# A two-layer adapter kernel on one core: five places in place of four for the raw pieces of its weights, and one store moved to the end of the first stage

## The chip, the cores and the metric

The kernel runs on 1 core of one Trainium2 chip. Its time is device microseconds (us); less is better. The profile is of one execution, with times from its first to its last instruction.

## The reference

Two layers work on `x` (8 sequences of 512 rows, 2048 wide, float32), each with its input added:

```python
# layer 0: LoRA, an adapter chosen by each sequence's id, rank 16
Bx = jnp.einsum('bni,bri->bnr', x, B[adapter_ids])
x = x + jnp.einsum('bnr,bor->bno', Bx, A[adapter_ids])
# layer 1: a linear layer whose weights get 8 scaled integer matrices and an offset
W = weight + jnp.einsum('i,ijk->jk', scale * wscale, wq.astype(f32)) + jnp.dot(scale, wzp.astype(f32))
b = bias + jnp.einsum('i,ij->j', scale * bscale, bq.astype(f32)) + jnp.dot(scale, bzp.astype(f32))
x = x + jnp.einsum('bsi,oi->bso', x, W) + b
```

`weight` is 2048 x 2048, `wq` is 8 x 2048 x 2048 int32, `A` and `B` hold 64 adapters of 2048 x 16 and 16 x 2048.

## The kernel before

It computes x V plus a small product of rank 99, where V = W + 1 (the second layer with its own input). Products are taken in float16 parts: x and V are scaled by powers of two and split into a high and a low part, and three of the four products of parts are summed. What LoRA adds goes through T = x B, which is split into bfloat16 parts and transposed (`t_t`), and through G = A V, whose parts together with three rows of the bias stand in `g_st`.

V is built in 16 rows of 128 outputs. VectorE adds to a row of `weight` (1 MB, in `v_nat` or in `v_other`, a part of `half1`) 16 raw pieces of `wq` of 128 x 1024 int32 (512 KB), two for each of the 8 matrices, by one instruction each (line 985). A piece is loaded by SyncE into one of `WQ_SLOTS` places of `wq_sb`; SyncE waits until the piece that held the place is used (`wq_used`, line 407). In the same order SyncE issues the loads of `weight`: the next row of it goes out between a row's tenth and eleventh piece, once TensorE has turned the row whose place it takes, the one before (line 415). After its last piece a row is summed up by ScalarE (lines 673), gets its scale from VectorE, is scaled by ScalarE (line 689), turned by TensorE (line 1293), and split by ScalarE and VectorE (lines 680 and 965) into `vt`. GpSimd prepares the row's inverse scale and bias (lines 563 to 572), which TensorE spreads (line 1300).

The first stage (to about 389 us) builds rows 0 to 7 of V and has blocks 0 to 7 of x (128 rows each, 1 MB) loaded, scaled, turned and split. After each pair of V's rows TensorE computes 256 columns of G (line 1311) and the tiles of 8 blocks by 256 columns (line 1378), which take G and the bias from `g_st` (line 1387). The order of all this is one list, `first_steps`, sorted by numbers that count raw pieces: each engine goes through it and does its own part. A's split parts (`a_first`, in `half1`) are needed by G in this stage, and again after the main stage; for that they are stored once to `a_dram` (step `a_out`, line 784). At the end of the stage eight blocks' parts of x are stored too (steps `keep`, lines 728 and 730). The main stage (389 to 970 us) builds rows 8 to 15 between the tiles of the 24 other blocks, also through `wq_sb`; last come the tiles of the other half of the outputs from the kept parts of x, the greater part by Strassen's scheme, in which a raw place holds parts of x.

The buffer `x_low` (4 KB of each partition) belongs to a way of turning blocks of x by DMA. `BY_DMA`, the list of blocks that go that way, is empty.

Of the kernel before, what the change touches and what calls it, by code (L numbers as in the profile page):

```python
# [19 lines left out]
def build_program(nc, x, ids, scale, wq, wscale, bq, bscale, zp, lora_a, lora_b, weight, bias, out):  # L20
# [8 lines left out]
    P = 128  # L29
# [4 lines left out]
    KB = D // P  # L34
# [6 lines left out]
    PIECES = D // PIECE * ADAPTERS  # L41
    WQ_SLOTS = 4
    GROUP = 4
# [28 lines left out]
    with ctx:  # L72
# [54 lines left out]
        junk = xf[:, 3].bitcast(BF16)  # L127
        x_high = xf[:].rearrange("p n c -> p (n c)").bitcast(F16)[:, 0:D]

        def tiles_first(v):  # L130
            return v.rearrange("p (k c) -> p k c", k=KB)

        g_st = sb("g_st", [STACK, OUTS], BF16)
# [5 lines left out]
        diag = sb("diag", [P, P], F32)  # L139
        x_low = sb("x_low", [P, D], F16)  # L140
        t_lo = sb("t_lo", [P, RANK], F32)
# [50 lines left out]
        x_abs, x_scale, x_scaled = map(sem, ("x_abs", "x_scale", "x_scaled"))  # L192
        x_lo_ok = sem("x_lo_ok")
        xt_in = [sem("xt_in0"), sem("xt_in1")]
        tr_done, hi_done, tr_free = map(sem, ("tr_done", "hi_done", "tr_free"))
# [31 lines left out]
        B_STEPS = ((2, "b_abs"), (3.5, "b_scale"), (4, "b_turn"), (8.5, "b_lo"), (9, "b_out"), (11.5, "b_load"))  # L227
        A_STEPS = ((3, "a_abs"), (3.5, "a_sum"), (6, "a_scale"), (6.5, "a_spread"), (8, "a_scaled"), (10, "a_hi"), (14, "a_lo"), (15.5, "a_out"))
        X_STEPS = ((0, "x_abs"), (1.8, "x_scale"), (2.25, "x_scaled"), (3.69, "x_turn"), (6.75, "x_lo"))
# [41 lines left out]
        MAIN_N0 = STEPS * FIRST  # L271
        BY_DMA = ()
        ROW_SLOTS = SLOTS // ROWS
# [9 lines left out]

        def early(j):

            return j - 1 in BY_DMA and j >= 2

        def x_steps(j):

            if not 1 <= j < MAIN:  # L290
                return []
            late = 2 * (j - 1)
            if j not in BY_DMA:
                return [(late, 0.1, "x_abs"), (late, 6.5, "x_pow2"), (late, 7, "x_scaled")]
            if early(j):
                return [(late - 1, 11.5, "x_abs"), (late, 0.5, "x_pow2"), (late, 1, "x_high"), (late, 5, "x_low")]
            return [(late, 0.1, "x_abs"), (late, 6.5, "x_pow2"), (late, 7, "x_high"), (late, 11, "x_low")]

        main_steps = [[] for _ in range(SLOTS)]
        for j in range(MAIN):  # L300
            for slot, at, kind in x_steps(j):
                main_steps[slot].append((at, kind, j))
            main_steps[2 * j].append((0.2, "t_parts", j))
            main_steps[2 * j].append((8.5, "tt", j))
            if j + 1 < MAIN and j + 1 not in BY_DMA:
                for m, at in enumerate(X_TURN_AT):
                    main_steps[2 * j + 1].append((at, "x_turn", (j + 1, m)))
# [17 lines left out]
        def x_landed(eng, j):  # L325

            if j in BY_DMA:
                eng.wait_ge(xt_in[j % 2], 32 * sum(n % 2 == j % 2 for n in BY_DMA if n <= j))
            elif j == 0:
                eng.wait_ge(tr_free, TR_BANKS + SETUP_GROUPS)  # L330
            else:
                eng.wait_ge(tr_free, TR_BANKS + main_group["x_turn", (j, GROUPS - 1)] + 1)
# [66 lines left out]
        def _(sp):  # L399
            AHEAD = 10  # L400

            def load_wq(r, pieces):
                for n in pieces:
                    a, h = n // 2, n % 2
                    if not (isinstance(r, int) and r * PIECES + n < WQ_SLOTS):
                        sp.wait_ge(wq_used, r * PIECES + n - WQ_SLOTS + 1)
                    sp.dma_start(wq_sb[:, n % WQ_SLOTS, :],
                                 wq_v[a, bass.ds(r, 1), :, h * PIECE:(h + 1) * PIECE].rearrange(
                                     "r p i -> (r p) i")).then_inc(wq_in[n % WQ_SLOTS], 16)

# [16 lines left out]
            for slot, steps in enumerate(main_steps):  # L427
                for _, kind, i in steps:
                    if kind == "terms":
                        r, n = i  # L430
                        ahead = r * PIECES + n + WQ_SLOTS
                        if ahead < 2 * ROWS * PIECES:
                            load_wq(ahead // PIECES, (ahead % PIECES,))
                    elif kind == "v_turn" and i[1] == GROUPS - 1 and i[0] + 1 < 2 * ROWS:
                        load_weight(i[0] + 1, v_nat[:], main_group[kind, i] + 1)
                    elif kind == "x_low":
                        sp.wait_ge(x_lo_ok, sum(n <= i for n in BY_DMA))
                        sp.wait_ge(tile_done, MAIN_N0 + 2 * (i - 2) + 3)
                        sp.wait_ge(kept[i % 2], 32 * (1 + i // 2))
                        for part, own in enumerate((x_high, x_low[:])):  # L440
                            sp.dma_start_transpose(out=xt[:, i % 2, part], in_=own).then_inc(xt_in[i % 2], 16)
                        if i + 1 < MAIN:
                            sp.dma_start(x_nat[:], x_v[FIRST + i + 1]).then_inc(x_in, 16)
            sp.wait_ge(wq_used, 2 * ROWS * PIECES)
# [215 lines left out]
        def _(act):  # L660
# [165 lines left out]

            def x_to_high(j):

                turned = [n for n in BY_DMA if n < j]
                act.wait_ge(x_scale, FIRST + j + 1)  # L830
                if turned:
                    x_landed(act, turned[-1])
                act.activation(tiles_first(x_high), x_nat[:].rearrange("p (c k) -> p k c", k=KB), ACT.Copy,
                               scale=x_sc[:, j % PER_BATCH, 0:1]).then_inc(x_scaled, 1)

            def main():
                act.wait_ge(g_first_out, 16 * G_STORES * STEPS)
                for slot, steps in enumerate(main_steps):
# [3 lines left out]
                    for _, kind, i in steps:  # L842
                        if kind == "x_abs":
                            x_abs_sums(FIRST + i)
                        elif kind == "x_scaled":
                            x_to_scale(FIRST + i, i % PER_BATCH)
                        elif kind == "x_high":
                            x_to_high(i)
                        elif kind == "tt":
                            act.wait_ge(kept[i % 2], 32 * (1 + i // 2))  # L850
                            tt_copy(FIRST + i, i % 2)
                            act.wait_ge(tt_ok, FIRST + i + 1)
                            keep(slice(FIRST + i, FIRST + i + 1), xt[:, i % 2], i % 2, kept[i % 2])
                        elif kind == "x_turn":
                            j, m = i
                            g = main_group[kind, i]
                            if m == 0:
                                act.wait_ge(kept[j % 2], 32 * (1 + j // 2))
                            x_hi(xt[:, j % 2], m, g, g % TR_BANKS)
                            if m == GROUPS - 1 and j + 1 < MAIN:  # L860
                                load_x(FIRST + j + 1)
                        elif kind == "v_abs":
                            v_abs_sums(i, v_nat[:])
                        elif kind == "v_scaled":
                            v_to_scale(i, v_nat[:])
                        elif kind == "v_turn":
                            r, m = i
                            g = main_group[kind, i]
                            v_hi(1, r, m, g, g % TR_BANKS)
                        elif kind == "v_rows":  # L870
                            v_rows(i)
# [78 lines left out]
        def _(dve):  # L950
# [25 lines left out]
            def v_terms(r, pieces, v=v_nat[:]):  # L976
                for n in pieces:
                    a, h = n // 2, n % 2
                    if n == 0:
                        dve.wait_ge(w_in, 16 * (r + 1))  # L980
                    dve.wait_ge(wq_in[n % WQ_SLOTS], 16 * (r * (PIECES // WQ_SLOTS) + n // WQ_SLOTS + 1))
                    if n >= 2:
                        dve.wait_ge(wq_used, r * PIECES + n - 1)
                    dst = v[:, h * PIECE:(h + 1) * PIECE]
                    dve.scalar_tensor_tensor(dst, wq_sb[:, n % WQ_SLOTS, :], coef[:, 0, a:a + 1], dst,  # L985
                                             ALU.mult, ALU.add).then_inc(wq_used, 1)
# [143 lines left out]

            def x_to_low(j):
                dve.wait_ge(x_scaled, FIRST + j + 1)
                dve.scalar_tensor_tensor(tiles_first(x_low[:]), x_nat[:].rearrange("p (c k) -> p k c", k=KB),
                                         x_sc[:, j % PER_BATCH, 0:1], tiles_first(x_high), ALU.mult,
                                         ALU.subtract).then_inc(x_lo_ok, 1)

            def main():
                for steps in main_steps:
                    for _, kind, i in steps:
# [3 lines left out]
                        elif kind == "x_pow2":  # L1143
                            x_pow2(FIRST + i, i % PER_BATCH)
                        elif kind == "x_low":
                            x_to_low(i)
                        elif kind == "x_turn":
# [383 lines left out]
```

## Time and profile before

| | |
|---|---|
| median of 3 runs | 1634.39 us (1630.55 to 1634.57) |
| the profiled execution | 1627.36 us, span 1625.7 us |
| TensorE busy | 1487.9 us (92%) |
| VectorE busy | 968.2 us (60%) |
| ScalarE, GpSimd busy | 529.0 us (33%), 371.1 us (23%) |
| moved by DMA | 301.12 MB, mean 185 GB/s |
| mean granted clock of TensorE | 0.973 |

The profiled execution is one run of its own, so its time stands beside the median and needn't be it. Busy shares are means over stages with different limits. PE is TensorE's matmuls, PEld its weight loads, DVE is VectorE, ACT ScalarE, POOL GpSimd, SP SyncE; a "q" behind a name is the engine's sequencer, which issues DMAs.

### The profile page before, as it was taken

What the parts mean: (1) busy time and instruction counts of PE and PEld (TensorE: products, weight loads), DVE (VectorE), ACT (ScalarE), POOL (GpSimd) and SP (SyncE); (2) the same over time, 40 slices, a digit from 0 to 9 for tenths busy, and PEclk for the clock granted to TensorE, in tenths of its full rate; (3) what the DMA queues carried; (4) which work ended last, traced back from release to release, by engine and by line L of the source; (5) the groups of instructions that cost most, each with busy time, mean ns of one, the idle gap of its engine ahead of it and who ended that gap; (6) DMA issues with size and microseconds to landing.
All of it is one profiled execution on the core that took longest, in us unless ns stands there. A gap on an engine that the chain in (4) does not pass through costs nothing.

```text
span 1625.7 us, 22735 instructions
## 1 busy us (share of the span) xinstructions
PE 1487.9 (92%) x8946; PEld 842.4 (52%) x8946; DVE 968.2 (60%) x1578; ACT 529.0 (33%) x832; POOL 371.1 (23%) x539
## 2 busy tenths in 40 slices
PE   1336888999999999999999999999999999999996
PEld 0335777887555555555555554444444444444442
DVE  2787677713554646454545548957655666666650
ACT  1565432223435343434434331222222222222220
POOL 2024363542112111111211111111212122212111
PEclk9858999999999999999999999999999999999998
DMA  8887789974676758585766742312222222323210
GB/s 258 289 319 268 278 304 331 304 288 165 221 265 225 244 209 290 194 291 187 275 215 236 259 166 77 132 52 92 84 86 91 79 84 81 99 96 99 89 62 26
DMA packets 91434, 301.12 MB, mean 185 GB/s; under 512 B 19657, under 2 KB 23195, under 8 KB 80192
## 3 DMA queue, kind: packets, MB, share of 16 engines
q1 hardware_dynamic: 60272, 188.00, 34.5%
q10 hardware_dynamic: 14768, 70.13, 11.7%
q0 software_dynamic: 16288, 41.55, 7.2%
q8 instruction: 70, 1.15, 0.3%
q14 instruction: 36, 0.29, 0.1%
HBM read 226.05 MB, written 73.18 MB: 184 GB/s over the span
## 4 chain that ended last, share of the span: by engine, by line
PE 78%; DMA 9%; DVE 5%; issue 3%; ACT 3%; POOL 1%; DVEq 1%; POOLq 0%; ACTq 0%
PE acc L1394 32%; PE tr L1459 18%; PE acc L1459 13%; DMA wq_sb<-in_wq 5%; PE acc L1378 5%; PE tr L1293 4%; PE g_ps L1311 2%; DVE v_nat L985 1%; ACT xf L673 1%; PE misc L1320 1%; DVE half L985 1%; DMA half<-in_lora_a 1%; PE tr L1465 1%; DMA g_st<-bias_stack 1%; PE acc L1399 1%
## 5 line engine op out<-in xcount | busy, mean ns | idle before, releaser
L1394 PE MATMUL acc<-vt,xt 128*128 128x512 f16 x2304 | 524.3, 379 | 0.0
L1394 PEld LDWEIGHTS acc<-vt,xt 128*128 128x128 f16 x2304 | 222.4, 98 | 233.5
L985 DVE SCALAR_TENSOR_TENSOR v_nat<-wq_sb,coef,v_nat 128x1024 f32<-128x1024 int32 x192 | 239.6, 1282 | 11.4 <-DMA wq_sb<-in_wq 11.0
L536 POOL TENSOR_TENSOR out_sb<-out_sb,v_inv 128x512 f32<-128x512 f32 (+1 forms) x88 | 91.1, 1036 | 626.1 <-ACT out_sb L738 626.0
L965 DVE TENSOR_TENSOR xt<-tr,xt 128x512 f16<-128x512 f32 x104 | 71.0, 690 | 172.2 <-ACT xt L680 172.2
L637 POOL TENSOR_TENSOR xt<-xt,v_inv 128x512 f32<-128x512 f32 x56 | 70.7, 1262 | 396.2 <-ACT xt L908 395.6
L1459 PE MATMUL tr<-vt,wq_sb 128*128 128x512 f16 x672 | 149.6, 379 | 0.8 <-issue 0.8
L1459 PE MATMUL acc<-half,wq_sb 128*128 128x512 f16 x672 | 149.6, 379 | 0.0
L1378 PE MATMUL acc<-vt,half 128*128 128x256 f16 x1152 | 129.3, 273 | 1.4 <-ACT out_sb L738 1.4
L1378 PEld LDWEIGHTS acc<-vt,half 128*128 128x128 f16 x1152 | 112.0, 98 | 15.6 <-ACT out_sb L738 2.2
L738 ACT ACTIVATE out_sb<-acc,x_sc 128x512 f32<-128x512 f32 (+1 forms) x80 | 47.9, 600 | 206.6 <-PE acc L1399 124.7
L1459 PEld LDWEIGHTS tr<-vt,wq_sb 128*128 128x128 f16 x672 | 65.6, 98 | 80.5 <-issue 1.3
L1459 PEld LDWEIGHTS acc<-half,wq_sb 128*128 128x128 f16 x672 | 65.7, 98 | 79.4
L985 DVE SCALAR_TENSOR_TENSOR half<-wq_sb,coef,half 128x1024 f32<-128x1024 int32 x64 | 83.8, 1338 | 26.4 <-DMA wq_sb<-in_wq 26.2
L680 ACT ACTIVATE xt<-tr 128x512 f16<-128x512 f32 x104 | 60.5, 593 | 99.2 <-PE tr L1293 99.2
L1293 PE MATMUL tr<-ident,x_nat 128*128 128x128 f32 x464 | 71.1, 284 | 18.4 <-ACT x_nat L717 18.4
L1293 PEld LDWEIGHTS tr<-ident,x_nat 128*128 128x128 f32 x464 | 69.4, 193 | 32.4 <-ACT x_nat L717 18.8
L1394 PE MATMUL acc<-half,xt 128*128 128x512 f16 x384 | 84.2, 379 | 0.0
L1243 DVE TENSOR_TENSOR xf<-xf 128x512 f32<-128x512 f32 x56 | 83.9, 1538 | 0.0
L717 ACT ACTIVATE x_nat<-x_nat,x_sc 128x2048 f32<-128x2048 f32 x29 | 58.0, 2001 | 61.4 <-DVE x_sc L961 61.4
L1459 PE MATMUL acc<-vt,x_nat 128*128 128x512 f16 x336 | 74.8, 379 | 0.0
L1459 PE MATMUL tr<-vt,x_nat 128*128 128x512 f16 x336 | 74.8, 379 | 0.0
(193 smaller groups left out, 1826.6 us busy)
## 6 DMA issues: line engine op xcount, KB each, us to landing
wq_sb<-in_wq SPq DMA_DIRECT2D x256, 512.0 KB, 5.8
x_nat<-in_x ACTq DMA_DIRECT2D x29, 1024.0 KB, 6.8
xt_parts<-xt ACTq DMA_DIRECT2D x26, 1024.0 KB
wq_sb<-xt_parts SPq DMA_DIRECT2D x42, 512.0 KB, 4.2
out<-out_sb POOLq DMA_DIRECT2D x56, 256.0 KB, 3.0
out<-xt POOLq DMA_DIRECT2D x56, 256.0 KB, 3.1
v_nat<-in_weight SPq DMA_DIRECT2D x12, 1024.0 KB, 6.0
v_nat<-xt_parts SPq DMA_DIRECT2D x14, 512.0 KB, 4.0
```

The lines of the kernel that those rows point to most:

```text
L536: pool.tensor_tensor(own, own, v_inv[:, cols], ALU.mult).then_inc(out_ready, 1)
L637: pool.tensor_tensor(own, own, v_inv[:, cols], ALU.mult).then_inc(pair_mult, 1)
L680: act.activation(dst, group_view(tr[bank]), ACT.Copy).then_inc(hi_done, 1)
L717: act.activation(place, place, ACT.Copy, scale=x_sc[:, scale_slot, 0:1]).then_inc(x_scaled, 1)
L738: act.activation(out_sb[:, parity, 0:size], acc[parity][:, 0:size], ACT.Copy, scale=inv).then_inc(acc_free, 1)
L965: dve.tensor_tensor(dst, group_view(tr[bank]), part_hi, ALU.subtract).then_inc(tr_free, 1)
L985: dve.scalar_tensor_tensor(dst, wq_sb[:, n % WQ_SLOTS, :], coef[:, 0, a:a + 1], dst, ALU.mult, ALU.add).then_inc(wq_used, 1)
L1243: dve.tensor_tensor(f_tile(2 + j), f_tile(2 + j), f_tile(j), ALU.subtract).then_inc(prep_step, 1)
L1293: last = pe.transpose(tr[bank][:, i * P:(i + 1) * P], by_tile[:, m * GROUP + i, :], ident[:])
L1378: pe.matmul(bank, xt_first[q][:, px, k, :], vt0[:, pv, k, step * GP:(step + 1) * GP], start=(k == 0 and s == 0), stop=False)
L1394: pe.matmul(bank[:], xt[:, slot, px, k, :], vt[half][:, pv, k, col:col + TILE], start=(k == 0 and s == 0), stop=False)
L1459: last = pe.matmul(bank[:], x_part[:, px, k, :], v_part(pv, k), start=(start and k == 0 and s == 0), stop=False, skip_group_check=True)
```

## The change

`WQ_SLOTS` becomes 5. A piece's place was its number in the row modulo 4; it is now its number counted over all rows modulo 5, since 16 is no multiple of 5, and the semaphores' counts follow. The step `a_out` goes from 15.5 to 129.5 in `A_STEPS`. `x_low`, `x_high` and every branch for `BY_DMA` go; a fifth place takes the 4 KB of each partition that `x_low` had.

```diff
-    WQ_SLOTS = 4
+    WQ_SLOTS = 5
...
-        x_low = sb("x_low", [P, D], F16)
...
-        A_STEPS = ((3, "a_abs"), (3.5, "a_sum"), (6, "a_scale"), (6.5, "a_spread"), (8, "a_scaled"), (10, "a_hi"), (14, "a_lo"), (15.5, "a_out"))
+        A_STEPS = ((3, "a_abs"), (3.5, "a_sum"), (6, "a_scale"), (6.5, "a_spread"), (8, "a_scaled"), (10, "a_hi"), (14, "a_lo"), (129.5, "a_out"))
...
                     if not (isinstance(r, int) and r * PIECES + n < WQ_SLOTS):
                         sp.wait_ge(wq_used, r * PIECES + n - WQ_SLOTS + 1)
-                    sp.dma_start(wq_sb[:, n % WQ_SLOTS, :],
+                    slot = (r * PIECES + n) % WQ_SLOTS
+                    sp.dma_start(wq_sb[:, slot, :],
                                  wq_v[a, bass.ds(r, 1), :, h * PIECE:(h + 1) * PIECE].rearrange(
-                                     "r p i -> (r p) i")).then_inc(wq_in[n % WQ_SLOTS], 16)
+                                     "r p i -> (r p) i")).then_inc(wq_in[slot], 16)
...
-                    dve.wait_ge(wq_in[n % WQ_SLOTS], 16 * (r * (PIECES // WQ_SLOTS) + n // WQ_SLOTS + 1))
+                    used, slot = divmod(r * PIECES + n, WQ_SLOTS)
+                    dve.wait_ge(wq_in[slot], 16 * (used + 1))
```

SyncE's queue at the program's start, before; `wq_sb` are the raw places, and `[waits wq_used]` marks pieces that wait for a place:

```order
L415 DMA v_nat<-in_weight 128x2048
L407 DMA wq_sb<-in_wq 128x1024 x4
L407 DMA wq_sb<-in_wq 128x1024 [waits wq_used] x6
L415 DMA half<-in_weight 128x2048
L407 DMA wq_sb<-in_wq 128x1024 [waits wq_used] x16
L415 DMA v_nat<-in_weight 128x2048 [waits tr_done]
```

The same place in the changed kernel:

```order
L395 DMA v_nat<-in_weight 128x2048
L387 DMA wq_sb<-in_wq 128x1024 x5
L387 DMA wq_sb<-in_wq 128x1024 [waits wq_used] x5
L395 DMA half<-in_weight 128x2048
L387 DMA wq_sb<-in_wq 128x1024 [waits wq_used] x16
L395 DMA v_nat<-in_weight 128x2048 [waits tr_done]
```

Five pieces go out without a wait where four did; the loads of `weight` keep their places among the pieces, and what a waiting piece waits for is one piece further back. At the end of the first stage 27 pieces stand between two loads of `weight` where 26 did.

ScalarE's queue where A's parts were stored, before (`a_parts` is `a_dram`):

```order
L666 DMA x_nat<-in_x 128x2048
L673 ACTIVATE xf,sums<-half 128x1024 x2
L784 DMA a_parts<-half 128x4096
L673 ACTIVATE xf,sums<-v_nat,c 128x1024 x2
L717 ACTIVATE half<-half,x_sc 128x2048
```

ScalarE's queue in the changed kernel, behind the sums of V's row 7:

```order
L710 ACTIVATE out_sb<-acc,x_sc 128x256 x4
L645 ACTIVATE xf,sums<-half,c 128x1024 x2
L756 DMA a_parts<-half 128x4096
L700 DMA xt_parts<-xt 128x4096
L702 DMA t_stack<-t_t 99x128
L710 ACTIVATE out_sb<-acc,x_sc 128x256
L661 ACTIVATE half<-half,v_sc 128x2048
```

The store has gone from between the sums of x's block 1 and of V's row 0 to just ahead of the first of the eight stores of x's parts; around it nothing else moved.

## Rows read from the trace of the kernel before

**Rows 1.** The engines by stretches: busy us and instructions of each, clock, DMA share, GB/s

```profile
0.00:66.00 66.00, 15.27 (x68) 14.27 (x68) 31.47 (x56) 17.94 (x21) 10.57 (x26) 1.00 0.81 256
66.00:80.00 14.00, 4.68 (x48) 4.21 (x48) 9.32 (x19) 9.46 (x15) 1.93 (x6) 0.63 0.97 344
80.00:120.00 40.00, 14.82 (x150) 13.60 (x150) 35.31 (x62) 27.03 (x40) 9.48 (x21) 0.54 0.90 325
195.00:323.00 128.00, 116.33 (x1011) 101.74 (x1010) 101.46 (x120) 36.04 (x61) 65.09 (x99) 0.97 0.89 310
323.00:355.00 32.00, 28.65 (x259) 25.22 (x258) 6.00 (x16) 8.69 (x15) 16.42 (x34) 1.00 0.99 364
355.00:389.00 34.00, 34.00 (x337) 30.68 (x335) 4.45 (x10) 9.01 (x16) 8.13 (x14) 1.00 0.25 85
389.00:970.00 581.00, 577.35 (x3590) 313.07 (x3587) 307.00 (x662) 242.51 (x365) 96.12 (x123) 1.00 0.68 235
```

**Rows 2.** The chain of waits, 60 to 125 us: start, us, what

```profile
66.49 11.60 DMA wq_sb<-in_wq
```

**Rows 3.** Who VectorE waited for, 66 to 120 us: total, times, longest

```profile
DVE half L985 <- DMA wq_sb<-in_wq: 6.9, 5, 2.4
```

**Rows 4.** The same, 195 to 323 us

```profile
DVE half L985 <- DMA wq_sb<-in_wq: 15.9, 14, 3.3
DVE v_nat L985 <- DMA wq_sb<-in_wq: 7.3, 6, 2.5
```

**Rows 5.** Who TensorE waited for, 171 to 389 us

```profile
PE tr L1293 <- ACT v_nat L689: 8.9, 3, 4.9
...
PE g_ps L1300 <- POOL b_three L572: 2.9, 2, 1.5
PE tr L1293 <- ACT half L689: 2.3, 2, 1.7
```

**Rows 6.** TensorE's timeline at the turns of rows 2 and 4 of V

```profile
170.98 3.68 PE L1293 MATMUL tr<-ident,v_nat 128*128 128x128 f32 x16 [4.87 <-ACT v_nat L689]
...
239.47 3.18 PE L1293 MATMUL tr<-ident,v_nat 128*128 128x128 f32 x16 [2.51 <-ACT v_nat L689]
```

**Rows 7.** The chain of waits over the first 400 us

```profile
22.06 13.04 DMA half<-in_lora_a
...
126.46 7.39 DMA bt<-b_parts
...
159.45 6.75 DMA x_nat<-in_x
...
305.61 5.34 PE acc L1378 x48
...
346.73 6.67 DMA g_st<-xf
```

**Rows 8.** DMA issues of the first 400 us: KB each, median us to landing

```profile
a_parts<-half ACTq DMA_DIRECT2D x1, 1024.0 KB, 10.7
```

**Rows 9.** VectorE's timeline, raw pieces: start, us, what, idle time before

```profile
74.38 1.28 DVE L985 SCALAR_TENSOR_TENSOR half<-wq_sb,coef,half 128x1024 f32<-128x1024 int32 x1 [1.64 <-DMA wq_sb<-in_wq]
78.11 1.28 DVE L985 SCALAR_TENSOR_TENSOR half<-wq_sb,coef,half 128x1024 f32<-128x1024 int32 x1 [2.45 <-DMA wq_sb<-in_wq]
...
251.79 1.28 DVE L985 SCALAR_TENSOR_TENSOR half<-wq_sb,coef,half 128x1024 f32<-128x1024 int32 x1 [3.32 <-DMA wq_sb<-in_wq]
```

**Rows 10.** Who VectorE waited for, 120 to 171 us

```profile
DVE xf L1038 <- PE g_ps L1311: 3.8, 1, 3.8
...
DVE v_nat L985 <- DMA wq_sb<-in_wq: 3.6, 2, 2.9
```

**Rows 11.** The instructions of the places wq_sb, 195 to 323 us

```profile
L407 SPq DMA_DIRECT2D wq_sb<-in_wq x65: 327/328/432, 195.1 to 322.9; - x65
...
DMA to landing us min/median/max: 3.7/5.9/9.9
```

**Rows 12.** SyncE's timeline at a load of weights

```profile
242.68 0.33 SPq L415 DMA_DIRECT2D v_nat<-in_weight  x1
```

More of the change, by code:

```diff
@@ L127, in build_program @@
         junk = xf[:, 3].bitcast(BF16)
-        x_high = xf[:].rearrange("p n c -> p (n c)").bitcast(F16)[:, 0:D]
-        def tiles_first(v):
-            return v.rearrange("p (k c) -> p k c", k=KB)
         g_st = sb("g_st", [STACK, OUTS], BF16)
@@ L192, in build_program @@
         x_abs, x_scale, x_scaled = map(sem, ("x_abs", "x_scale", "x_scaled"))
-        x_lo_ok = sem("x_lo_ok")
-        xt_in = [sem("xt_in0"), sem("xt_in1")]
         tr_done, hi_done, tr_free = map(sem, ("tr_done", "hi_done", "tr_free"))
@@ L271, in build_program @@
         MAIN_N0 = STEPS * FIRST
-        BY_DMA = ()
         ROW_SLOTS = SLOTS // ROWS
@@ L282, in row_slot @@
             return max(0, ROW_SLOTS * i + at)
-        def early(j):
-            return j - 1 in BY_DMA and j >= 2
         def x_steps(j):
-            if not 1 <= j < MAIN:
-                return []
             late = 2 * (j - 1)
[L293 to L297, printed above, removed]
+            return [(late, 0.1, "x_abs"), (late, 6.5, "x_pow2"), (late, 7, "x_scaled")] if 1 <= j < MAIN else []
         main_steps = [[] for _ in range(SLOTS)]
@@ L304, in build_program @@
             main_steps[2 * j].append((8.5, "tt", j))
-            if j + 1 < MAIN and j + 1 not in BY_DMA:
+            if j + 1 < MAIN:
                 for m, at in enumerate(X_TURN_AT):
@@ L325, in x_landed @@
         def x_landed(eng, j):
-            if j in BY_DMA:
-                eng.wait_ge(xt_in[j % 2], 32 * sum(n % 2 == j % 2 for n in BY_DMA if n <= j))
-            elif j == 0:
+            if j == 0:
                 eng.wait_ge(tr_free, TR_BANKS + SETUP_GROUPS)
@@ L435, in _ @@
                         load_weight(i[0] + 1, v_nat[:], main_group[kind, i] + 1)
[L436 to L443, printed above, removed]
             sp.wait_ge(wq_used, 2 * ROWS * PIECES)
@@ L825, in _ @@
             act.wait_ge(a_out, 16)
[L827 to L834, printed above, removed]
             def main():
@@ L846, in main @@
                             x_to_scale(FIRST + i, i % PER_BATCH)
-                        elif kind == "x_high":
-                            x_to_high(i)
                         elif kind == "tt":
@@ L984, in v_terms @@
                     dst = v[:, h * PIECE:(h + 1) * PIECE]
-                    dve.scalar_tensor_tensor(dst, wq_sb[:, n % WQ_SLOTS, :], coef[:, 0, a:a + 1], dst,
+                    dve.scalar_tensor_tensor(dst, wq_sb[:, slot, :], coef[:, 0, a:a + 1], dst,
                                              ALU.mult, ALU.add).then_inc(wq_used, 1)
@@ L1128, in _ @@
                     g_parts(i, g_ps[:, 0:GP], g_f, g_rest, [g_p[:, n] for n in range(3)])
[L1131 to L1135, printed above, removed]
             def main():
@@ L1144, in main @@
                             x_pow2(FIRST + i, i % PER_BATCH)
-                        elif kind == "x_low":
-                            x_to_low(i)
                         elif kind == "x_turn":
```

## The prediction

> **What bounds the kernel now.** I read the engines' busy time by stretches first [rows 1]. From 389 to 970 us TensorE is busy 577.35 of 581 us at granted clock 1.00, and the part after it is products too: there only less TensorE work would shorten the run, and the change takes none away. Before that stands the first stage, where V's rows 0 to 7 are built, with DMA share 0.97 from 66 to 80 us, 0.90 from 80 to 120 and 0.89 from 195 to 323. TensorE is busy in only 14.82 us of the 40 from 80 to 120, but in 116.33 of the 128 from 195 to 323. So the stage has two halves: an early one in which VectorE and the loads lead, and a later one in which TensorE nearly fills its time with tiles.
>
> Next the chain of waits through the early half [rows 2]. Between 66 and 107 us it runs again and again through transfers of raw pieces, each starting when a place came free, the longest from 66.49 us for 11.60 us. VectorE's waits in that stretch [rows 3] are 6.9 us at 5 pieces, and there is little other idle time in it: from 66 to 120 us it is busy 9.32 + 35.31 = 44.6 of 54 us [rows 1], and what is left beside those waits are the short steps between small instructions. From 195 to 323 us it waits 15.9 + 7.3 = 23.2 us for pieces, 14 + 6 times [rows 4].
>
> What TensorE waits for in the later half decides how much of that reaches the end [rows 5]: turning a row of V after ScalarE has scaled it, 8.9 us in 3 waits and 2.3 in 2, and 2.9 us in 2 waits for GpSimd's part of a row's scale. The longest, 4.87 us, ends at 170.98 us [rows 6], and the chain comes to it through x's load of 6.75 us [rows 7], for which ScalarE stood still before it scaled that row, so it isn't V's. What is V's is 8.9 - 4.9 + 2.3 + 2.9 = 9.2 us.
>
> **The change, part by part.** The sum is made against the profiled execution, 1627.4 us (span 1625.7); the median of the three runs is 1634.4, 7.0 us above it, and I carry the difference over unchanged.
>
> *A's store leaves its place at 67 us.* It moves 1 MB = 1.05e6 bytes and took 10.7 us to land [rows 8]. In the stretch in which it ran the engines moved 344 GB/s at share 0.97, full, so it takes 1.05/0.344 = 3.0 us of them. In just that stretch lie the 11.60 us transfer and two of VectorE's waits: 1.64 and 2.45 us [rows 9]. Without the store the pieces land up to 3.0 us earlier. The bounds are 0 (something else fills the gap) and 4.1; I take **-3.0**, since the store's bytes are in the same full queue as the piece that VectorE waits for.
>
> *A's store arrives at 320 to 330 us,* ahead of eight stores of x's parts, and the fifth place lets one more piece of row 8 be loaded there. Together 1.57 MB in a stretch with share 0.99 and 364 GB/s: 4.3 us more transfer. Neither is waited for before the main stage, and from about 355 us on the engines had little to do. What can suffer is the load of the bias and G rows, 6.67 us [rows 7], for which TensorE waits before it closes two tiles. It already runs beside these stores, which make it as slow as they can by sharing, so more of the same behind it adds little. Bounds 0 and 4.3; I take **+0.5**. ScalarE's own issue of the store costs about what another such issue does, under half a microsecond, and lies under the wait for the row's scale.
>
> *A fifth place at the start.* One more piece goes out ahead of x's first blocks and of the LoRA rows. The chain starts with the last part of A's load, 13.04 us [rows 7]; behind it come ScalarE's absolute values and TensorE's sums of A, and everything after them shifts with it. One piece is 0.524 MB; at 344 GB/s it takes 1.5 us, at the 256 GB/s of the first 66 us 2.0 us. Bounds 0 (it fits ahead of the LoRA load) and 2.0; I take **+1.5**.
>
> *A fifth place from 80 to 120 us.* The waits left are 6.9 - 4.1 = 2.8 us. The engines have room for some: 325 GB/s at 0.90, against 344/0.97 = 355 GB/s when full, so 40 us of traffic fit in 36.6. Bounds 0 and 2.8; **-2.0**, about two thirds, since a tenth of room in 40 us is 3.4 us and part of it falls where nobody waits. From 120 to 171 us I count nothing: VectorE's waits for pieces there are mostly 3.6 us at two pieces, ahead of a wait of 3.8 us for TensorE [rows 10]; what is saved there is waited away. Behind it TensorE stands still for x's load.
>
> *A fifth place after 171 us.* Room first: 310 GB/s at share 0.89 is 348 GB/s when full, so the traffic of 128 us would fit in 114, 14 us less. The places are the limit as far as four pieces in 5.9 us (the median to landing [rows 11]) are 4 x 0.524/5.9 = 355 GB/s, while a piece that goes alone lands in 3.7. A fifth piece in flight is asked for about one piece earlier (65 pieces in 128 us, 2.0 us each [rows 11]), and most of the waits are shorter than that. But not all are waits for a place: SyncE issues a row's eleventh piece only after the next row of `weight`, and that waits until TensorE has turned the row before: once it goes out at 242.68 us [rows 12], and VectorE waits 3.32 us before the piece at 251.79 [rows 9]. Rows 2 to 6 of V all stand so. Those waits are tied to TensorE and a place does not shorten them. So each row's scale comes earlier by the waits of its own second half and of the next row's first four pieces, some 2 to 3.5 us a row, and is pinned again behind the turn. Carried through rows 3 to 6, TensorE gets back some 2.4 of the 2.51 us before it turns row 4 [rows 6], less before row 3, most of what precedes rows 5 and 6, and about half of GpSimd's 2.9: together some 6 of the 9.2 us. Bounds 0 and 9.2; **-6.0**. Row 7 gains more, but in TensorE's order five tiles stand between the turns of rows 6 and 7, and they take it five times 5.3 us [rows 7], which covers that.
>
> A rule from the Trainium skill speaks against the fifth place, and the sum goes without it. The row first: a piece alone lands in 3.7 us, the shortest of 195 to 323 us. The Trainium skill (DMA: Bandwidth & Descriptors, Anatomy of one DMA) fits 2.0 us plus the bytes at 436 GB/s, estimated 3.2 us for a piece. By that rule four places give a piece 3 x 1.28 = 3.8 us of VectorE's work [rows 9] as cover, which is enough, and the waits would come from shared engines alone; the sum would then lose its -2.0 and -6.0. The page's fit is for GpSimd's queue, and the median of 5.9 us in the row is what VectorE really meets, so I keep the row and make the other case a rival.
>
> *The unused buffer and its branches* issued nothing, so their cost is 0, and no cover is needed. The main stage gets the fifth place too, but TensorE idles only 3.7 us in 581 there [rows 1]: nothing to gain, and a piece that comes earlier stands in nobody's way at a share of 0.68.
>
> Sum: -3.0 + 0.5 + 1.5 - 2.0 - 6.0 = **-9.0 us**, 1618.4 for the profiled execution, **1625.4 us** for the median.
>
> **Rivals.**
> *The engines are as good as full* and a fifth piece only waits longer in the queue: share 0.89 to 0.90 speaks for it, 355 against 310 GB/s against it. Then the -2.0 and the -6.0 drop out: -3.0 + 0.5 + 1.5 = -1.0, 1633.4 us. The page's rule above leads to this case too.
> *The queue grows for everybody (slower).* Five pieces in flight instead of four make the other queues' loads wait a quarter longer, and these are on the chain and have no second place: A's load 13.04 us, the B parts' 7.39, x's 6.75, the G rows' 6.67 [rows 7], 33.9 us in all, a quarter of which is 8.5. With A's 3.0 us gained and no wait of VectorE shortened: +5.5, 1639.9 us. It decides once these four together grow by more than 3.0 us plus whatever VectorE wins, and shows as slower from 7.9 us on. Against it: the engines have 10% of room, so the growth should be well below a quarter.
> *All waits go.* 4.1 + 2.8 + 9.2 = 16.1 us, with nothing lost at the ends: 1618.3 us. The tie to the turned row speaks against it.
>
> **How the numbers follow.** The forecast (gain 4.9 to 13 us, 1621 to 1629.5) gets 0.60, the full engines 0.22, the growing queue 0.07, all waits gone 0.11. A measurement of this kernel tells about 0.3%, 4.9 us, from no change. Faster by more: 0.60 + 0.11, less 0.03 of the forecast for its lower edge, 0.68. Slower: 0.07, the growing queue. Same: 0.22 + 0.03 = 0.25. The range has to reach from the last rival (1618) over the second (1633.4) with a little for the spread of runs: 1618 to 1635; the growing queue and the outermost gains stay out.
>
> **What would show it.** VectorE's waits for pieces from 66 to 80 us gone or under 1 us; from 195 to 323 us down from 23 to about 12, with those at each row's eleventh piece left; the DMA share there above 0.92; A's load landing 1 to 2 us later; TensorE's waits for scaled rows of V under 3 us after 171 us; its first product of the main stage at about 380 us, where it was 389, and all later work moved by the same. Wrong it is if the median time to landing grows from 5.9 to 7 us or more with VectorE's waits unchanged (the second rival), if the loads on the chain grow by as much (the third), or if rows of V come earlier and the first main product doesn't, because TensorE's own order holds it.

## The result, and the profile after

The changed kernel takes 1621.24 us, median of 4 runs (1620.34 to 1623.07); the kernel before took 1632.85 beside it (4 runs, 1630.55 to 1634.57). The ratio is 0.9936, with an interval of 0.9919 to 0.9952: faster by 0.64%, where 1625.4 us had been forecast. A second measurement of both, each against a common run of the kernel before, gave 1622.12 us for the change, ratio 0.9939 [0.9926, 0.9951].

The engines by stretches in the changed kernel, columns as in [rows 1]:

```profile
66.00:80.00 14.00, 5.93 (x56) 5.47 (x55) 13.24 (x25) 9.90 (x16) 1.58 (x7) 0.74 0.93 332
80.00:120.00 40.00, 17.26 (x159) 15.07 (x157) 35.31 (x60) 29.31 (x43) 12.54 (x21) 0.54 0.89 338
195.00:323.00 128.00, 118.17 (x1058) 104.16 (x1056) 102.56 (x124) 39.18 (x67) 70.65 (x102) 1.00 0.93 340
355.00:384.00 29.00, 29.00 (x291) 26.24 (x290) 4.45 (x10) 8.85 (x16) 6.36 (x11) 1.00 0.22 78
```

From 66 to 80 us VectorE is now busy 13.24 of 14 us, where it was 9.32. From 195 to 323 us the DMA share has risen from 0.89 to 0.93 and the rate from 310 to 340 GB/s: the room seen in [rows 1] was real, and the fifth place uses it. TensorE does 118.17 us of work there in place of 116.33, and at granted clock 1.00, which is 2.4 GHz, in place of a mean of 0.97.

Who VectorE waited for after the change, 66 to 120 us and then 195 to 323 us: total, times, longest.

```profile
DVE v_nat L947 <- DMA wq_sb<-in_wq: 0.3, 1, 0.3
```

```profile
DVE v_nat L947 <- DMA wq_sb<-in_wq: 7.2, 4, 3.2
...
DVE half L947 <- DMA wq_sb<-in_wq: 6.2, 6, 2.5
```

Against [rows 3] the early waits for pieces are gone, 6.9 us at five pieces against 0.3 at one. Against [rows 4] the later ones fell from 23.2 us in 20 waits to 13.4 in 10. Three of those left take 3.2, 2.5 and 2.2 us, 7.9 us in all, each ahead of a row's eleventh piece; no other is over 1.4 us. The second of the three in VectorE's timeline:

```profile
247.25 1.28 DVE L947 SCALAR_TENSOR_TENSOR half<-wq_sb,coef,half 128x1024 f32<-128x1024 int32 x1 [2.49 <-DMA wq_sb<-in_wq]
```

The load of `weight` that stands ahead of that piece in SyncE's order, which waits for the turn of a row:

```profile
238.67 0.33 SPq L395 DMA_DIRECT2D v_nat<-in_weight  x1
```

TensorE's turns of rows 2 and 4 of V after the change (start, us, what, idle time before):

```profile
171.18 3.68 PE L1247 MATMUL tr<-ident,v_nat 128*128 128x128 f32 x16 [5.75 <-ACT v_nat L661]
...
236.56 2.08 PE L1247 MATMUL tr<-ident,v_nat 128*128 128x128 f32 x16 [1.33 <-ACT v_nat L661]
```

Row 2 is turned at 171.18 us, where it was 170.98 [rows 6]: up to there nothing was gained. Row 4 is turned 2.9 us earlier, and in 2.08 us in place of 3.18. The chain of waits of the changed kernel over its first 400 us shows where the first half lost what it had gained:

```profile
22.20 16.18 DMA half<-in_lora_a
...
125.79 7.66 DMA bt<-b_parts
...
159.16 7.24 DMA x_nat<-in_x
...
341.77 6.47 DMA g_st<-xf
```

The last part of A lands at 38.4 us, where it landed at 35.1, so everything behind it starts 3.3 us later; the other three loads on the chain changed by +0.3, +0.5 and -0.2 us [rows 7]. TensorE's timeline at the first products of the main stage, before and then after the change:

```profile
389.03 5.34 PE L1394 MATMUL acc<-vt,xt 128*128 128x512 f16 x24
```

```profile
383.89 5.34 PE L1348 MATMUL acc<-vt,xt 128*128 128x512 f16 x24
```

It begins 5.1 us earlier, at 383.9 us, where about 380 had been forecast. From there to the end the kernel before took 1236.7 us and the changed one 1236.2, and every kernel below between 1236.1 and 1237.5: all differences that the traces of this study show lie in the first stage.

A's store landed in 5.9 us in its new place (7.0 in a second trace), where it took 10.7 [rows 8].

### The profile page after: what moved, and what is told of

It is laid out like the page before. It is cut to its first block, busy times and chain, and to the rows that moved or that the text cites. A ratio compares the mean times of both kernels' runs of the same rounds, so it can differ in the third digit from the quotient of the medians.

```text
span 1620.1 us, 22735 instructions
## 1 busy us (share of the span) xinstructions
PE 1485.1 (92%) x8946; PEld 840.7 (52%) x8946; DVE 967.0 (60%) x1578; ACT 528.1 (33%) x832; POOL 375.0 (23%) x539
## 3 DMA queue, kind: packets, MB, share of 16 engines
q10 hardware_dynamic: 14768, 70.13, 11.8%
## 4 chain that ended last, share of the span: by engine, by line
PE 83%; DVE 4%; DMA 4%; ACT 3%; issue 3%; POOL 2%; DVEq 1%; POOLq 0%; ACTq 0%; SPq 0%
PE acc L1348 33%; PE tr L1413 18%; PE acc L1413 13%; PE acc L1332 7%; PE tr L1247 5%; PE g_ps L1265 2%; ACT xf L645 2%; DVE v_nat L947 1%; DMA wq_sb<-in_wq 1%; DMA half<-in_lora_a 1%; PE misc L1274 1%; PE tr L1419 1%; PE acc L1353 1%; DVE xt L926 1%; PE misc L1275 0%
## 5 line engine op out<-in xcount | busy, mean ns | idle before, releaser
L1413 PE MATMUL tr<-half,v_nat 128*128 128x512 f16 x336 | 74.8, 379 | 0.0
```

Source lines behind the costliest of these rows:

```text
L1413: last = pe.matmul(bank[:], x_part[:, px, k, :], v_part(pv, k), start=(start and k == 0 and s == 0), stop=False, skip_group_check=True)
```

## The experiments

Diffs are against the changed kernel. The runs were taken on four chips. Each median stands beside that of the kernel before on the same chip, and each ratio is against it: 1631.74 us for the first four, 1633.35 for the next four, 1631.93 for three, 1631.39 for the last. Where two kernels from different chips are compared by their medians, the chips' own difference of up to 2 us is in the result.

**Both kernels again.** No edit.

> The kernel before once more, unchanged, for a second profile of it. The profiled pair shows 5.6 us of the difference (spans 1625.7 and 1620.1), the medians 11.6 us. If the profile of before was a lucky execution, this one's span is nearer 1631 and its first main product later than the 389 us of the first profile, with the excess in the first stage. If the difference lies outside what a profile shows, the span is 1626 again. Ratio 1.00 within 0.3%.

> The changed kernel, unchanged, for a second profile and more times. Theory (places and store shorten the first stage): ratio 0.993 to 0.997. First product of the main stage at 383 to 385 us.

The kernel before gave 1632.98 us, ratio 1.0006 [0.9997, 1.0015]: no difference where nothing changed. The changed kernel gave 0.9939. In its trace A landed at 39.1 us against 36.0 in the second trace of the kernel before, and the first main product stood at 384.8 against 390.3, 5.5 us earlier after 5.1 in the first pair. So both shifts repeat from trace to trace.

**The two halves of the change.** The fifth place alone, with A's store back at 67 us, and the moved store alone, with four places:

```diff
-(129.5, "a_out")
+(15.5, "a_out")
```

> Five places, A's store left at its early place. Theory of the prediction: the places bring 6.0 + 2.0 us less what the start costs, the store 3.0 less 0.5; so about 2.5 us slower than the changed kernel, ratio to before near 0.996. Rival (the engines are full and the store is what counts): no faster than before, 0.999 to 1.002.

```diff
-WQ_SLOTS = 5
+WQ_SLOTS = 4
```

> Four places, A's store at the stage's end. Theory of the prediction: 2.5 us faster than before, ratio 0.9985; VectorE's waits for pieces after 195 us as before, some 23 us. Rival (the store is what counts): as fast as the changed kernel, 0.994.

The place alone: 1621.83 us, ratio 0.9940 [0.9926, 0.9954], the same as both together. The store alone: 1627.70, 0.9976 [0.9966, 0.9985]. The two gains don't add: by the medians the store is worth 4.0 us (1631.7 - 1627.7) with four places and nothing with five.

With five places and the store early VectorE waits 2.9 us for pieces from 66 to 120 us and row 2 of V is turned at 173.7 us, 2.0 to 2.5 us later than in the two traces of the changed kernel (171.7 and 171.2); by the first main product they stand alike, 384.7 against 383.9 and 384.8.

The trace of the store alone does not show the 4.0 us. VectorE's waits for pieces from 66 to 120 us fell from 6.9 to 3.6 us, but row 2 was turned at 170.7 us (170.4 and 171.0 before) and the first main product came later than before, where the kernel before had it at 389.0 and 390.3:

```profile
392.00 5.34 PE L1348 MATMUL acc<-vt,xt 128*128 128x512 f16 x24
```

That execution took 1629.8 us, 2.1 above the kernel's median, and the traced ones of the kernel before lie some 5 us below theirs. So that fewer waits for pieces followed from the store's move is shown; how its gain reached the end is not.

**Four of the five first pieces, then the fifth.** Is the 3.3 us that A lost the opening burst? Here the fifth piece waits for VectorE to have used the first:

```diff
-load_wq(0, range(WQ_SLOTS))
+load_wq(0, range(WQ_SLOTS - 1))
+sp.wait_ge(wq_used, 1)
+load_wq(0, (WQ_SLOTS - 1,))
```

> The changed kernel, but SyncE sends the fifth piece only once piece 0 is used. Theory (the fifth piece in the opening queue delays A's load, seen as 35.1 to 36.0 us before and 38.4 to 39.2 us after): A's last part lands at about 35.5 us again and the kernel is 1.5 to 3 us faster than the changed one, 1619 to 1620.5. Rival (the delay at the start is swallowed later, by the load of x that ScalarE waits for near 165 us): A lands earlier but the time stays at 1622.

A landed at 38.2 us, in place of 38.4 and 39.1, and the time was 1620.97 us, 0.9921 [0.9904, 0.9938], not to be told from the change's. Pieces 4 to 8 were all issued by 17 us, since VectorE frees places that early. What counts is not when the fifth piece is asked for but how many pieces are asked for while A's load is pending: by 18 us eight in the kernel before, nine in the changed one and in this one.

**No piece beyond the first five until A has landed.**

```diff
 load_wq(0, range(WQ_SLOTS))
+sp.wait_ge(a_in, 16 * BATCHES)
```

> The changed kernel, but pieces 5 and later wait until all of A has landed. Theory: A lands at 31 to 34 us, 5 to 8 us before the changed kernel; VectorE may wait a few us for piece 5, so 3 to 6 us faster than the changed kernel, 1616 to 1619. Rival (swallowed later): 1622.

The step of the chain that was 13.04 us before and 16.18 after the change:

```profile
22.13 7.91 DMA half<-in_lora_a
```

A landed at 30.0 us, 8.3 earlier than in the changed kernel, the first main product stood at 375.8, 8.1 earlier, and the time was 1612.70 us, 9.4 under the change, ratio 0.9872 [0.9853, 0.9890]. Four pieces fewer stand ahead of A, about 2.1 us each, and the start's shift passes to the end nearly one to one.

**Three places,** a step in the other direction (the memory for four stays reserved, and one of them is left unused):

```diff
-WQ_SLOTS = 5
+WQ_SLOTS = 3
...
-wq_sb = sb("wq_sb", [P, WQ_SLOTS, PIECE], I32)
+wq_sb = sb("wq_sb", [P, 4, PIECE], I32)
```

> The changed kernel with three of the places in use. Theory (a place more or less moves each piece's request by one piece, 2 us, in a loop that VectorE meets): VectorE's waits after 171 us rise from 16 us (five) and 29 us (four) to 50 us or more, and the time goes to 1645 or more; A lands at 33 to 35 us. Rival (the shared engines limit, not the places): 1628 to 1634.

1657.05 us, 1.0152 [1.0134, 1.0169]. The stretch 195 to 323 us in this kernel, and VectorE's waits in it:

```profile
195.00:323.00 128.00, 102.59 (x840) 87.79 (x838) 83.01 (x97) 29.62 (x51) 48.36 (x90) 0.90 0.78 267
```

```profile
DVE v_nat L947 <- DMA wq_sb<-in_wq: 25.0, 20, 3.0
DVE half L947 <- DMA wq_sb<-in_wq: 18.5, 12, 4.9
```

With three, four and five places the pieces' median time to landing is 5.5, 5.9 and 6.5 us, the rate 267, 310 and 340 GB/s at share 0.78, 0.89 and 0.93, and VectorE's waits from 171 us to the main stage are 55.5, 25.2 and 16.0 us (29.1 and 16.5 in the second traces of four and five). A piece lands later the more are in flight, but VectorE waits less.

**The tied waits.** The next load of `weight` goes out two pieces later:

```diff
-AHEAD = 10
+AHEAD = 12
```

> The changed kernel with the next row of weight asked for after a row's twelfth piece and not its tenth. Theory (the eleventh piece stands behind the wait for the turned row): the waits of 2.2 to 3.2 us before pieces 74, 90 and 106 go, and of the 16 us of waits after 171 us 4 to 6 go, if the weight row doesn't come late instead; gain 0 to 3 us. Rival (the loads only swap places, and the row of weight comes too late for the next row's first piece): 1622 to 1626, with waits at the rows' first pieces.

1618.94 us, 0.9910 [0.9895, 0.9925]. VectorE's waits for pieces after 171 us:

```profile
DVE half L947 <- DMA wq_sb<-in_wq: 9.2, 9, 2.4
...
DVE v_nat L947 <- DMA wq_sb<-in_wq: 1.6, 4, 0.6
```

The changed kernel has 16.0 us there, this one 10.8, and TensorE's waits for scaled rows of V, row 2's aside, fell from 2.6 us to 1.9. VectorE's waits ahead of pieces 74, 90 and 106, each a row's eleventh, were 3.22, 2.49 and 2.19 us in the changed kernel and are gone here. One of them moved along with the load, to the thirteenth piece of row 5:

```profile
249.00 5.68 DVE L947 SCALAR_TENSOR_TENSOR half<-wq_sb,coef,half 128x1024 f32<-128x1024 int32 x4 [2.38 <-DMA wq_sb<-in_wq]
```

So the waits at the eleventh pieces were tied to the turned row. What they are worth is some 3 us by the medians (1622 against 1618.9, on different chips), close to what can be told; its profiled execution, 1623.4 us, shows no gain: the first main product stands at 384.7 us.

**What a fifth place is worth when the start can't lose.** Four places, and A's load protected as above:

```diff
-WQ_SLOTS = 5
+WQ_SLOTS = 4
-load_wq(0, range(WQ_SLOTS))
+load_wq(0, range(WQ_SLOTS + 1))
+sp.wait_ge(a_in, 16 * BATCHES)
```

(The fifth piece is loaded into the first place once that is used, and the loop goes on behind it.)

> Four places, A's store at the stage's end, pieces 5 and later held until A has landed, as in the five-place kernel that took 1612.7 us. The opening is then the same for both. Theory (what a fifth place costs is its one more piece ahead of A, 3 us; what it brings, it brings behind the opening): A lands near 30 us in both, and four places take 8 to 11 us more, 1621 to 1624, since four places without the hold take 1627.7 and get back only the 5 us of A's landing. Rival (five places need no hold to win, the hold and the places gain the same time): within 3 us of 1612.7.

1623.09 us, 0.9950 [0.9930, 0.9970], with A at 31.1 us and VectorE's waits after 171 us at 28.6. Against 1612.70 with five places the place is worth 10.4 us by the medians, 11.8 if each is set against the kernel before on its own chip (8.8 and 20.7 us under it), and 9.5 by the first main product, 385.3 against 375.8.

**The findings put together.** Five places, A protected, `AHEAD = 12`; then, in the second kernel, the load of x's block 1 issued behind A's, too; in the third, A's store back at 67 us:

```diff
-load_first_x(1)
...
 act.activation(by_batch(a_abs), a_nat, ACT.Abs)
+load_first_x(1)
```

> Five places, pieces 5 and later held until A has landed, and the next row of weight asked for after the twelfth piece. Theory (the two gains lie in different stretches and add): 1609 to 1611. Rival (both give VectorE time that TensorE then spends): 1612 to 1614.

> As the one before, and block 1 of x (1 MB) is asked for only behind A, too. Theory (every byte ahead of A costs at the start, at the 200 GB/s at which the engines move there to 340 at most: 3 to 5 us): A lands at 26 to 28 us, 1605 to 1608, unless x's block 1 then comes too late for its sums near 58 us. Rival (block 1 lands ahead of the LoRA rows' slow stretch anyway): within 1.5 us of the one before.

> The fastest kernel so far (1606.4 us: five places, pieces and block 1 of x held until A has landed, weights after the twelfth piece) with A's store back at its early place. Theory (with five places VectorE has the cover to ride over the store's 3 us): within 2 us, as with the unheld kernels (1621.8 early, 1622.1 late). Rival (the early half is fuller here, since the held loads come behind A and meet the store): 2 to 4 us slower, 1608.5 to 1610.5.

1610.81 us, 0.9869 [0.9848, 0.9891]; 1606.42, 0.9843 [0.9821, 0.9864]; and 1610.52, 0.9871 [0.9851, 0.9891]. The first is no better by its ratio than A's protection alone, so no gain of `AHEAD` could be told here, though its first main product stood at 373.1 against 375.8. The second is the best version of the study, 25.5 us under the kernel before. Its step of the chain:

```profile
22.29 5.05 DMA half<-in_lora_a
```

A lands at 27.3 us, where it landed at 30.4 in the first. The third says that the moved store is worth 4 us again once the start is clean (4.4 by the first main product, 368.7 against 373.1): that the later half absorbs its gain, as in the changed kernel, does not hold here.

## Why the prediction came out, step by step

The direction was right, and the median came 4.2 us below the forecast. But the term for the start was too small and that for the early half too large, the difference carried over to the median did not hold, and two mechanisms were not foreseen: TensorE's clock, and waits for ScalarE that took the place of waits for pieces.

*The fifth place at the start* (+1.5, bounds 0 to 2.0) is the step that failed: A landed 3.3 us later in one pair of traces and 3.0 in the other, outside the bounds. The piece had been priced at the engines' rate when full and at the mean of 66 us. But A's load ends in a stretch of its own. The kernel before, 10 to 30 us:

```profile
10.00:19.00 9.00, 0.66 (x2) 0.36 (x2) 5.02 (x9) 0.00 (x0) 4.63 (x10) 1.00 1.05 388
19.00:30.00 11.00, 0.00 (x0) 0.00 (x0) 0.00 (x0) 0.00 (x0) 3.59 (x7) 1.00 1.01 204
```

The share stays full while the rate halves, and at 204 GB/s a piece of 0.524 MB costs an estimated 2.6 us. That was to be read beforehand: the share says that the engines are occupied, not how much they move. That this stretch is why the piece cost so much is argued, not shown. The 1.05 MB of x's block 1 cost A 3.0 us in the last experiments (30.36 against 27.34), which is 1.5 us for as much as a piece holds, the price that the prediction had used.

*A's store and the fifth place up to 120 us* (-3.0 and -2.0). From the use of piece 14 to that of piece 40 VectorE took 64.0 us before and 60.1 after, 3.9 gained of 5.0. Its waits for pieces did go, from 7.1 us to 0.3, as the step said. But 2.9 us of waits for ScalarE's sums of rows came in their place, where it had none, while its busy time stayed (54.6 and 54.5 us). The prediction had counted a piece that comes earlier as time gained, without asking what VectorE would wait for next. x's load and the idle time behind it took 0.5 to 0.9 us of it back. Together with the start the early half came to +0.2 us at row 2's turn, where the sum had -3.5. By the medians of the experiments the store was worth 4.0 us alone (forecast -3.0 + 0.5), inside its bounds; its trace does not show that.

*The store's arrival at 320 to 330 us* (+0.5). The load of the bias and G rows took 6.47 us in place of 6.67. It cost nothing that the traces show; the lower bound held, and the cover named (it runs beside eight stores already) was enough.

*The fifth place after 171 us* (-6.0, bounds 0 to 9.2). From row 2's turn to the first main product it took 218.0 us and now 212.7, so -5.3; against the forecast the size is about right, but half of it came another way, so that is in part luck. Of the 9.2 us of waits that the step had counted, 2.6 for scaled rows and 3.4 for GpSimd were left: 3.2 us went, not 6.0. GpSimd's waits, of which half were to go, grew from 2.9 us, and from 1.9 to 3.8 in the second pair. TensorE's idle time fell from 15.0 to 13.0 us, and in the second pair from 15.1 to 11.4. The rest is busy time of the same instructions, 203.0 to 199.7 us, and 204.8 to 201.7 in the second pair. The part of it that can be placed is the clock. The kernel before in short stretches around row 4's turn and around the G products that follow, the same columns, granted clock third from the end:

```profile
236.00:239.00 3.00, 0.95 (x9) 0.60 (x7) 2.10 (x8) 1.68 (x1) 1.56 (x3) 1.00 0.82 274
239.00:240.00 1.00, 0.53 (x4) 0.53 (x5) 0.93 (x1) 0.77 (x2) 0.92 (x2) 1.00 0.96 360
240.00:241.00 1.00, 1.00 (x8) 1.00 (x7) 0.69 (x2) 0.62 (x2) 0.86 (x3) 0.58 0.97 385
241.00:242.00 1.00, 1.00 (x6) 1.00 (x5) 1.00 (x2) 0.74 (x2) 1.00 (x2) 0.50 0.79 254
242.00:244.00 2.00, 2.00 (x13) 1.51 (x12) 2.00 (x2) 1.45 (x4) 1.25 (x2) 0.60 0.87 270
244.00:248.00 4.00, 4.00 (x39) 3.59 (x38) 4.00 (x6) 0.47 (x1) 1.24 (x2) 1.00 0.92 330
...
278.00:280.00 2.00, 2.00 (x12) 1.39 (x11) 2.00 (x2) 0.00 (x0) 1.70 (x2) 0.50 0.94 358
280.00:282.00 2.00, 2.00 (x15) 1.60 (x14) 0.28 (x1) 0.00 (x0) 0.48 (x2) 0.72 0.97 381
```

Its timeline at the second place, and the same products in the changed kernel:

```profile
277.58 7.07 PE L1311 MATMUL g_ps<-vt,half 128*128 128x256 f16 x48 [1.43 <-ACT b_row L701]
```

```profile
271.24 5.40 PE L1265 MATMUL g_ps<-vt,half 128*128 128x256 f16 x48 [1.18 <-ACT b_row L673]
```

After a wait of 2.51 us TensorE starts on the row, its clock falls to 0.50, the level of 1.2 GHz, and stays there to 243 us or so; the 48 G products, behind three waits of 1.4 to 1.7 us, took 7.07 us, and with shorter waits ahead of them 5.40. The Trainium skill (TensorE: Matmul & The Clock Gate, The HAM clock gate) has the clock halved once the engine was idle and given back after sustained work. The trace agrees: 1.10 us were lost on the 16 transposes and 1.67 on these 48 products.

What a single place wins is not sure, though. In the second pair row 4's transposes took 3.61 us before and 2.07 after, but the 48 products 7.04 before and, in the changed kernel too, 7.01. And with the store moved alone row 4's turn stood behind a wait of 2.51 us as well, without a slower clock. The two lines:

```profile
272.27 7.01 PE L1265 MATMUL g_ps<-vt,half 128*128 128x256 f16 x48 [1.17 <-ACT b_row L673]
```

```profile
238.84 2.07 PE L1247 MATMUL tr<-ident,v_nat 128*128 128x128 f32 x16 [2.51 <-ACT v_nat L661]
```

Over all kernels the granted clock of 195 to 323 us goes with the waits: 0.90 with three places, 0.96 and 0.97 with four, 0.99 and 1.00 with five. In both pairs shorter waits so paid twice, about 2 to 4 us in idle time and 3 in busy time. The kernel with `AHEAD = 12` as its only edit is a counterexample: with fewer waits still its busy time in this part was 203.6 us.

What had been said of the tied waits held: those at the eleventh pieces stayed in the changed kernel, and went when the load of `weight` moved. TensorE's waits for scaled rows of V, less row 2's, came to 8.4 - 5.8 = 2.6 us, under 3 as forecast.

*The unused buffer, the main stage* (0 and 0): 1236.7 and 1236.2 us from the first main product on, so the 0 held.

**The rivals.** *The engines as good as full* falls: a fifth place gained 5.6 us on top of the late store (1627.70 to 1622.12) and 10.4 us with A protected. The fit of the Trainium skill (DMA: Bandwidth & Descriptors, Anatomy of one DMA) gives an estimated 3.2 us for a piece, which would make four places enough. In the changed kernel pieces landed in 3.7 us at the shortest and 6.5 at the median beside the other traffic, and the measurement decides: four were not enough. *The queue grows for everybody* was right in kind and small in size: the four loads grew by 3.1 + 0.3 + 0.5 - 0.2 = 3.7 us in place of 8.5, nearly all of it A's, and VectorE won more than that. *All waits go* would have given 1618.3; the tied waits stayed.

**The sum.** In the profiles the gain is 1625.7 - 1620.1 = 5.6 us of span, made of 5.1 to the first main product and 0.5 behind it; by the medians it is 11.6, and 9.6 to 10.9 in the second measurement, against 9.0 forecast. Measured one by one, the terms come to +3.3 - 3.9 + 0.8 + 0.0 - 5.3 = -5.1, not -9.0.

The sum was made for the profiled execution, 1618.4 us, and that came to 1621.8, 3.4 too high. The median was forecast by adding the 7.0 us by which that of the kernel before lay above its profiled execution. The changed kernel's median lies 0.6 us below its own. This step was off by 7.6 us, more than any term, and the two errors partly cancel: 3.4 - 7.6 = -4.2. So it is in part luck that the median came this near to the forecast. The profiled executions of the kernel before, 1627.4 and 1628.1 us, lie at the low edge of its runs (up to 1637), those of the changed kernel, 1621.8 and 1623.1, in the upper part of theirs, and that with `AHEAD = 12` 4.5 us above its median. What the kernel before loses in its other executions, some 5 us, no trace here shows, and it stays open. A sixth place wasn't tried.

## What to carry to other kernels

A deeper prefetch is worth what its waits cost on the engine behind the prefetching one, and it is paid for at the start, where its first transfers stand ahead of a load that the whole program waits for: hold the prefetch back until that load has landed, and the place is worth more (here 9.5 to 11.8 us, in place of 5.6 by the medians and 7.2 to 8.1 by the first main product). Read the rate of the stretch that a transfer falls in beside the share, and look for both in windows of 10 us. Where waits go, ask what the engine waits for next. Where waits ahead of TensorE's bursts get shorter, look at the granted clock too, as the same products may become shorter. And don't carry the distance between one traced execution and the median over to another kernel: here it went from 5.5 us to -0.6.

## What the runs showed of the hardware

- From 19 to 30 us the DMA engines were occupied throughout and moved about half of what they move elsewhere: share 1.01 and 204 GB/s before, 1.03 and 192 after, against 1.05 and 388 just ahead. In that stretch the sixteen loads of the LoRA matrices, 128 KB each, were under way. That they are the cause was only argued; no run changed their shape.
- A 512 KB piece more, asked for ahead of A's landing, moved its landing by 3.0 and 3.3 us (from eight pieces to nine), and four pieces fewer by 2.1 us each, against 1.4 to 1.5 us at 388 and 344 GB/s.
- An idle stretch of 2.51 us ahead of row 4's turn was followed by granted clock 0.50, and 16 transposes took 3.18 us in place of 2.08; after 1.33 us of idle time in the changed kernel it stayed at 1.00. Behind an equal 2.51 us, in the kernel with the store moved alone, they took 2.07 us.
